# Routing stages: every second turned tile copied out of PSUM by VectorE instead of ScalarE

## The chip, the cores and the metric

The kernel runs on one core of a Trainium2 chip, as one launch. The metric is the device time of one execution in microseconds (us): 7914.09 as the median of three runs (7914.02 to 7919.87). The program's engines are named as in the profile: PE (TensorE), DVE (VectorE), ACT (ScalarE), POOL (GpSimd) and SP (SyncE, which only issues DMAs here). Each engine works through its own queue of instructions in order, and engines wait for each other through semaphores.

## The reference

A stack of four layers works on 6250 nodes of 256 features, in float32; every layer is a graph step and a feed-forward step, each behind a layer norm and added to `x`. Three of the feed-forward steps route every node to one or two of eight experts. Cut to what concerns the change:

```python
x = x + _L0_ffn_ref(_layernorm(x, axis=-1)[None], ...)   # one expert of eight per node, softmax weight, capacity 977
x = x + _L2_ffn_ref(_layernorm(x, axis=-1)[None], ...)   # the two best of eight, softmax weights
x = x + _L3_ffn_ref(_layernorm(x, axis=-1)[None], ...)   # the two best of eight, weight 1

# the routing part of each, with h the normalised rows
logits = h @ gate_w + gate_b                      # 6250 x 8
idx    = argmax or top_k(logits, 2)               # which experts
one_hot = jax.nn.one_hot(idx, E)
pos    = jnp.cumsum(one_hot, axis=0) ...          # the node's place in its expert's list
```

The other feed-forward step (`_L1_ffn_ref`) is a plain linear layer, and the graph steps (`_L0_gnn_ref` to `_L3_gnn_ref`) gather, weigh and sum rows along 100000 edges; the change does not touch them.

## The kernel before

The program is a sequence of stages, each in a `Phase` that ends with a barrier of all engines. The 6250 nodes are 49 tiles of 128 rows (`NT`), the last with 106, and seven groups of seven tiles (`GROUP`). A group is cut into two parts, one of four tiles and one of three: `PARTS` has 14 of them, part 2n and part 2n+1 for group n. So part 4 is tiles 14 to 17, part 5 is 18 to 20, part 6 is 21 to 24, and so on: the four-tile part of a group with an even number begins with an even tile, that of a group with an odd number with an odd one.

Two functions make a routing stage. `front` (called r0 in the text, tiles named `r_...` in the rows) is run once, for the first feed-forward step; `front_by_tile` (r2 in the text, also `r_...` in the rows, with other line numbers) is run twice, in the third and the fourth layer. Both hold, for each engine, a queue that is written out by hand in Python loops; no scheduler moves anything. What they do with a tile `t` of part `c`:

- ACT makes the normalised row tile (`normalise`, through `normalised`, L492), three tiles ahead (`LEAD`).
- PE turns it: two transposes of 128x128 into one of two PSUM buffers, `p_x[t % 2]` (L2219 in `front`, L2470 in `front_by_tile`). The buffer must be empty again, so the turn of tile t waits for the copy of tile t-2.
- ACT copies the turned tile from PSUM to `xt` in SBUF (`copy`, L2175 and L2434). In `front_by_tile` `xt` lies in a spare part of `agg`, and so the rows call it `agg`.
- When all tiles of a part are copied, PE multiplies them by the gate's weights (`logits`, L2228 and L2479, 512 or 384 columns into `p_l`), ACT copies the result (`copy_logits`, L2182 and L2441), and PE turns it back, tile by tile, into `p_log` (`turn_logits`, L2237 and L2488).
- When both parts of group n are there, DVE chooses: it adds the bias (`score`, L2292 and L2550), finds the best expert, in `front_by_tile` the second too, and makes counts (`cnt`) and running sums (`pre`, the scan L2304 and L2556, then the copy L2306 and L2558). The text calls this the selection. PE then makes positions from them (`positions`, L2245 and L2246, L2496 and L2497), and DVE goes on with the second half: in `front` the place of every row (`over`, L2314, to `put`) and its weight (L2328), in `front_by_tile` the ranks (L2561, L2562) and two one-hot tiles `spot` (L2568).
- In `front` POOL then scatters the group's seven tiles to the experts' lists, one indirect DMA per tile (L2153). In `front_by_tile` SP stores the rows and loads the experts' weights meanwhile, and DVE, ACT and PE invert the lists after the seven groups.

The order on PE is fixed by one loop over the parts: turn the tiles of part c, then the logits of part c-1, then the turned logits of part c-2, and for even c from 4 on the positions of group c/2 - 2. So positions of group n stand behind the turns of part 2n+4, and the turned logits that start DVE's group n+1 stand behind the turns of part 2n+5.

Of the kernel before, what the change touches and what calls it, by code (L numbers as in the profile page):

```python
# [2076 lines left out]
def front(nc, g, name, w, bias, top2, softmax, prefetch, room_known=None):  # L2077
# [3 lines left out]
    with Phase(nc, name) as ph:  # L2081
# [28 lines left out]
        loaded, seq, tri_ready, ops = (ph.sem(n) for n in ("loaded", "seq", "tri_ready", "ops"))  # L2110
        normal, named, turned, copied, multiplied, taken = (
            ph.sem(n) for n in ("normal", "named", "turned", "copied", "multiplied", "taken"))
        logged, read = ph.sem("logged"), ph.sem("read")
# [9 lines left out]
        with nc.Block() as block:  # L2123
# [35 lines left out]
            def _(ac):  # L2159
# [11 lines left out]
                def copy(c, u, t):  # L2171
                    ac.wait_ge(turned, t + 1)
                    if u == 0 and c >= 2:
                        ac.wait_ge(logged, c - 1)
                    nc.scalar.activation(xt[:, c % 2, :, u * P:(u + 1) * P], p_x[t % 2][:, :, :], ACT.Identity).then_inc(copied, 1)  # L2175

# [14 lines left out]
                for c in range(len(PARTS) + 2):  # L2191
                    for u, t in enumerate(PARTS[c]) if c < len(PARTS) else ():
                        if t + LEAD < NT:
                            normalise(t + LEAD)
                        copy(c, u, t)
                    if 1 <= c <= len(PARTS):
                        copy_logits(c - 1)
                    if c < len(PARTS) and c % 2 == 0:
                        name_rows(c // 2)
                    if weigh_early and c >= 4 and c % 2 == 0:  # L2200
                        exps(c // 2 - 2)
# [8 lines left out]
            def _(pe):  # L2210
                mm = nc.tensor.matmul

                def turn(t):
                    n, u = divmod(t, GROUP)
                    pe.wait_ge(normal, t + 1)
                    if t >= 2:
                        pe.wait_ge(copied, t - 1)
                    for k in range(2):
                        last = nc.tensor.transpose(p_x[t % 2][:, k, :], row[:, n % NB, u, k * P:(k + 1) * P], g.ident[:, :])  # L2219
                    last.then_inc(turned, 1)  # L2220

                def logits(c):
                    n = len(PARTS[c]) * P
                    pe.wait_ge(copied, PARTS[c].stop)
                    if c >= 1:
                        pe.wait_ge(read, c)
                    for k in range(2):
                        last = mm(p_l[0:E, 0:n], wsb[:, k, :], xt[:, c % 2, k, 0:n], start=(k == 0), stop=(k == 1))  # L2228
                    last.then_inc(logged, 1)
# [32 lines left out]
            def _(dv):  # L2262
# [15 lines left out]
                def pick_first(out, scores, peak, last):  # L2278

                    ch.do(V.tensor_reduce(out=peak, in_=scores, axis=AX.X, op=ALU.max))  # L2280
                    ch.do(V.tensor_tensor(eq[:, :, :], scores, over_e(peak), ALU.is_equal))
                    ch.do(V.tensor_tensor(eq[:, :, :], eq[:, :, :], em[:, :, :], ALU.mult))
                    ch.do(V.tensor_reduce(out=pick[:, :], in_=eq[:, :, :], axis=AX.X, op=ALU.min))
                    ch.do(V.tensor_tensor(out, em[:, :, :], over_e(pick[:, :]), ALU.is_equal))
                    if last:
                        ch.do(V.tensor_tensor(out, out, over_e(valid[:, :]), ALU.mult))
                for n in range(NG):
                    s, last, gs = n % 2, n == NG - 1, tiles_of(n)
# [16 lines left out]
                    dv.wait_ge(chosen, n + 1)  # L2305
                    ch.do(V.tensor_copy(cnt[:, 1 - s, :, 0:1], pre[:, s, :, GROUP:GROUP + 1]))  # L2306
                    if weigh_early:
                        if n >= 1:
                            dv.wait_ge(weighed, n)
                        V.tensor_tensor(tmp[:, :, :], sc, over_e(best[:, gs]), ALU.subtract).then_inc(less, 1)  # L2310
# [14 lines left out]
                    if weigh_early:  # L2325
                        dv.wait_ge(exped, n + 1)
                        ch.do(V.tensor_reduce(out=total[:, gs], in_=tmp[:, :, :], axis=AX.X, op=ALU.add))
                        V.reciprocal(row[:, n % NB, :, D + 1:D + 2].rearrange("p t a -> p (t a)"), total[:, gs]).then_inc(weighed, 1)  # L2328
                if softmax and top2:
                    ch.do(V.tensor_tensor(gap[:, :], best2[:, :], best[:, :], ALU.subtract))  # L2330
# [13 lines left out]
def front_by_tile(nc, g, name, w, bias, softmax, prefetch):  # L2344

    K, NG, NR, NV = 2, NT // GROUP, 8, 2
    with Phase(nc, name) as ph:
# [30 lines left out]
        loaded, seq, tri_ready, ops = (ph.sem(n) for n in ("loaded", "seq", "tri_ready", "ops"))  # L2378
        normal, turned, copied, multiplied, taken, chosen, counted, ranked = (
            ph.sem(n) for n in ("normal", "turned", "copied", "multiplied", "taken", "chosen", "counted", "ranked"))  # L2380
        logged, read = ph.sem("logged"), ph.sem("read")
# [9 lines left out]
        with nc.Block() as block:  # L2391
# [31 lines left out]
            def _(ac):  # L2423
# [6 lines left out]
                def copy(c, u, t):  # L2430
                    ac.wait_ge(turned, t + 1)
                    if u == 0 and c >= 2:
                        ac.wait_ge(logged, c - 1)
                    nc.scalar.activation(xt[:, c % 2, :, u * P:(u + 1) * P], p_x[t % 2][:, :, :], ACT.Identity).then_inc(copied, 1)  # L2434

# [8 lines left out]
                for c in range(len(PARTS) + 1):  # L2444
                    for u, t in enumerate(PARTS[c]) if c < len(PARTS) else ():
                        if t + LEAD < NT:
                            normalise(t + LEAD)
                        copy(c, u, t)
                    if c >= 1:
# [12 lines left out]
            def _(pe):  # L2462
                mm = nc.tensor.matmul

                def turn(t):
                    pe.wait_ge(normal, t + 1)
                    if t >= 2:
                        pe.wait_ge(copied, t - 1)
                    for k in range(2):
# [3 lines left out]
                def logits(c):  # L2473
                    n = len(PARTS[c]) * P
                    pe.wait_ge(copied, PARTS[c].stop)
                    if c >= 1:
# [45 lines left out]
            def _(dv):  # L2522
# [14 lines left out]
                def pick_first(out, scores, peak, code, last):  # L2537
# [6 lines left out]
                    if last:  # L2544
                        ch.do(V.tensor_tensor(out, out, over_e(valid[:, :]), ALU.mult))
                for n in range(NG):
                    s, last, gs = n % 2, n == NG - 1, tiles_of(n)
# [9 lines left out]
                    dv.wait_ge(chosen, n + 1)  # L2557
                    ch.do(V.tensor_copy(cnt[:, 1 - s, :, 0:1], pre[:, s, :, GROUP:GROUP + 1]))  # L2558
                    dv.wait_ge(counted, n + 1)
                    for k, chosen_one in enumerate((first, second)):  # L2560
# [6 lines left out]
                    for k in range(K):  # L2567
                        V.tensor_tensor(spot[:, k * NT + n * GROUP:k * NT + (n + 1) * GROUP, :], g.iota[:, :].unsqueeze(1).to_broadcast([P, GROUP, P]),  # L2568
                                        within[:, k, gs].unsqueeze(2).to_broadcast([P, GROUP, P]), ALU.is_equal).then_inc(spotted, 1)
                ch.do(V.tensor_scalar(tile_i[:, :, :], rank_i[:, :, :], 7, None, ALU.arith_shift_right))  # L2570
                ch.do(V.tensor_copy(tile[:, :, :], tile_i[:, :, :]))
# [1206 lines left out]
```

## Time and profile before

| | |
|---|---|
| median of three runs | 7914.09 us (7914.02 to 7919.87) |
| the profiled execution | 7913.66 us, of which its span 7911.9 us |
| busy, share of the span | PE 5111.1 us (65%), PE's weight loads 3931.8 (50%), DVE 3606.8 (46%), ACT 3204.7 (41%), POOL 4675.6 (59%) |
| mean granted clock of PE | 0.754 of full speed |
| HBM traffic | 91 GB/s over the span |
| ACT's copies of turned tiles | 49 in `front` (L2175), 98 in the two runs of `front_by_tile` (L2434), median 358 ns each |

The span is the time from the first to the last instruction; an engine's busy time is the union of its instructions. Most of the program is gather passes and experts. The page's chain of work that ended last covers only the final 60 us, so the routing stages have to be read by themselves, from their timelines.

### The profile page before, as it was taken

Reading aid. Unit: us, or ns where it says so; the run is one execution under the profiler, and the core shown is the slowest. Engines: PE = TensorE matmul, PEld = TensorE weight load, DVE = VectorE, ACT = ScalarE, POOL = GpSimd, SP = SyncE. Lnnn points to the kernel's source line nnn. Section 1 sums busy time; section 2 is a strip of 40 time slices with the busy share of each in tenths; the row PEclk is TensorE's granted clock in tenths of the full one; section 3 lists DMA queues with packets and bytes.
Section 4 is the critical chain, followed back from the end, with each engine's and each line's share of the span. In section 5 each row is a group of like instructions: output and inputs, shape, how many; then the busy total and the mean of one; then the engine's idle time right before and its main releaser. Section 6 shows DMA issues by size and latency. Waiting matters only on the chain. (4 is left out here: it accounts for less than half of the span.)

```text
span 7911.9 us, 115414 instructions
## 1 busy us (share of the span) xinstructions
PE 5111.1 (65%) x21923; PEld 3931.8 (50%) x21924; DVE 3606.8 (46%) x8810; ACT 3204.7 (41%) x8326; POOL 4675.6 (59%) x4875
## 2 busy tenths in 40 slices
PE   2679867777545555779734344566777566776796
PEld 1446545554434444469734344344555344555595
DVE  7634467777820000453500000456666566666533
ACT  2533244444343434433433333244444344445432
POOL 5033277777567777125277777677774777773253
PEclk8889977777777777789755555577778777777898
DMA  2432144444233333222311111344443344442324
GB/s 61 176 79 83 48 121 116 117 117 117 84 99 108 109 109 108 74 69 70 100 28 28 28 28 26 91 115 115 115 115 85 102 115 115 114 115 68 103 69 137
DMA packets 417890, 726.45 MB, mean 92 GB/s; under 512 B 129365, under 2 KB 278315, under 8 KB 414167
## 3 DMA queue, kind: packets, MB, share of 16 engines
q0 software_dynamic: 208256, 503.58, 23.5%
q1 hardware_dynamic: 202475, 208.74, 8.5%
q10 hardware_dynamic: 6508, 8.01, 0.3%
q14 instruction: 555, 4.55, 0.2%
q8 instruction: 96, 1.57, 0.1%
HBM read 596.63 MB, written 123.54 MB: 91 GB/s over the span
## 5 line engine op out<-in xcount | busy, mean ns | idle before, releaser
L1017 POOL DMA_INDIRECT g_rows<-table,src_idx x2326 | 2214.0, 952 | 710.0 <-issue 709.1
L1292 PE MATMUL g_p_win<-g_rows,g_hot 128*128 128x264 f32 (+1 forms) x4704 | 1507.4, 478 | 45.8 <-issue 42.8
L1292 PEld LDWEIGHTS g_p_win<-g_rows,g_hot 128*128 128x128 f32 x4704 | 1072.8, 239 | 308.6 <-issue 95.4
L1182 ACT ACTIVATE g_hot<-iota,near 128x128 f32<-128x128 f32 x2352 | 720.6, 386 | 423.7 <-PE g_p_win L1292 377.5
L1017 POOL DMA_INDIRECT g2p_rows<-rows,src_idx x771 | 734.8, 953 | 235.3 <-issue 235.3
L1017 POOL DMA_INDIRECT gcnp_rows<-table,src_idx x771 | 733.4, 951 | 235.5 <-issue 235.5
L1098 DVE TENSOR_TENSOR g_rows<-g_rows,g_p_w 128x1792 f32<-128x1792 f32 x336 | 679.0, 2021 | 27.0 <-ACT g_rows L1210 2.7
L1201 ACT ACTIVATE g_resets_f<-fwd_reset 128x112 f32 (+3 forms) x168 | 54.9, 327 | 1162.4 <-DVE g_b L1069 1047.2
L1249 PE MATMUL g_p_turn<-slide,g_a 128*8 128x128 f32 (+1 forms) x168 | 57.7, 344 | 711.9 <-DVE g_a L1057 711.9
L1105 DVE TENSOR_TENSOR agg<-agg,g2p_p_out 128x256 f32 x112 | 42.1, 418 | 941.0 <-PE g2p_p_out L1254 941.0
L1105 DVE TENSOR_TENSOR agg<-agg,gcnp_p_out 128x64 f32 x112 | 20.3, 221 | 955.5 <-PE gcnp_p_out L1254 955.5
L1292 PE MATMUL g2p_p_win<-g2p_rows,g2p_hot 128*128 128x256 f32 x1568 | 421.9, 435 | 33.1 <-DMA g2p_rows<-rows,src_idx 33.1
L1254 PE MATMUL gcnp_p_out<-gcnp_win,gcnp_moved 128*128 128x64 f32 x224 | 62.1, 433 | 562.4 <-DMA gcnp_rows<-table,src_idx 562.1
L3014 PE MATMUL e_p_h<-e_xt,e_w1c 128*128 128x128 f32 x3360 | 413.3, 277 | 1.5 <-DVE e_xt L3057 1.5
L1292 PEld LDWEIGHTS g2p_p_win<-g2p_rows,g2p_hot 128*128 128x128 f32 x1568 | 358.4, 229 | 102.7 <-issue 33.5
L2982 POOL DMA_INDIRECT back<-e_y,goes x210 | 213.5, 1017 | 316.5 <-DVE e_y L3063 312.5
L3021 PE MATMUL e_p_y<-e_w2s,e_ht 128*128 x1680 | 397.3, 379 | 1.2 <-ACT e_ht L3034 1.2
L1254 PE MATMUL g2p_p_out<-g2p_win,g2p_moved 128*128 128x256 f32 x224 | 114.8, 667 | 437.5 <-DMA g2p_rows<-rows,src_idx 437.0
L3014 PEld LDWEIGHTS e_p_h<-e_xt,e_w1c 128*128 128x128 f32 x3360 | 395.6, 193 | 2.3 <-DVE e_xt L3057 2.2
L2978 POOL DMA_INDIRECT e_xin<-rows,token x210 | 209.1, 996 | 313.2 <-SPq L2968 244.2
L3034 ACT ACTIVATE e_ht<-e_p_h,e_b1t 128x128 f32<-128x128 f32 x840 | 240.0, 369 | 338.5 <-PE e_p_h L3014 337.8
L1249 PEld LDWEIGHTS g_p_turn<-slide,g_a 128*8 128x8 f32 (+1 forms) x168 | 14.8, 88 | 723.2 <-issue 723.2
(837 smaller groups left out, 10737.1 us busy)
## 6 DMA issues: line engine op xcount, KB each, us to landing
g_stage<-table SPq DMA_DIRECT2D x3328, 1.0 KB
g_rows<-table,src_idx POOLq DMA_INDIRECT x2326
g2p_stage<-rows SPq DMA_DIRECT2D x1664, 1.0 KB
gcnp_stage<-table SPq DMA_DIRECT2D x1664, 0.2 KB
back<-agg SPq DMA_DIRECT2D x7, 1792.0 KB, 34.9
rows<-r_row SPq DMA_DIRECT2D x98, 128.0 KB, 4.2
gcn_row_in<-back SPq DMA_DIRECT2D x14, 896.0 KB, 7.3
c_row<-back SPq DMA_DIRECT2D x14, 896.0 KB, 13.3
```

The lines of the kernel that those rows point to most:

```text
L1017: gp.indirect_dma_start(rows[:, s, j, 0:width + H], None, table, bass.IndirectOffsetOnAxis(g.src_idx[:, at:at + 1], 0)).then_inc(got[s], 16)
L1098: V.tensor_tensor(x, x, weight[:, js, :].unsqueeze(3).to_broadcast([P, HALF, H, C]), ALU.mult).then_inc(weighed, 1)
L1105: V.tensor_tensor(into, into, p_out[k][:, 0:W], ALU.add).then_inc(added, 1)
L1182: last = nc.scalar.activation(hot[:, j, :], g.iota[:, :], ACT.Square, scale=-1.0, bias=g.near[:, bass.ds(c * J + j, 1)])
L1249: nc.tensor.transpose(out, src, g.ident[0:rows_in, 0:rows_in]).then_inc(turned, 1)
L1254: last = nc.tensor.matmul(p_out[k][:, 0:W], moved[:, s % 2, k * P:(k + 1) * P], win[:, :], start=True, stop=True)
L1292: last = nc.tensor.matmul(p_win[:, 0:W], hot[:, j, :], rows[:, s, j, :], start=(j == 0), stop=(j == J - 1))
L2978: gp.indirect_dma_start(xin[:, i % AHEAD, :], None, g.rows, bass.IndirectOffsetOnAxis(g.token[:, i:i + 1], 0)).then_inc(x_in[i % AHEAD], 16)
L2982: gp.indirect_dma_start(g.back, bass.IndirectOffsetOnAxis(g.goes[:, i:i + 1], 0), y[:, i % AHEAD, :], None, bounds_check=BACK - 1, oob_is_ ...
L3014: last = nc.tensor.matmul(p_h[s % 2][:, b, :], w1c[:, s % 2, k * F + b * P:k * F + (b + 1) * P], xt[:, s % 2, k, :], start=(k == 0), stop= ...
L3021: last = nc.tensor.matmul(p_y[s % 2][:, :], ht[:, s % 2, b, :], w2s[:, of(at), b * D:(b + 1) * D].rearrange("p a f -> p (a f)"), start=(b ...
L3034: last = nc.scalar.activation(ht[:, s % 2, b, :], p_h[s % 2][:, b, :], ACT.Gelu, bias=b1t[:, of(at), b:b + 1].rearrange("p a f -> p (a f)"))
```

## The change

In both functions the copies of even tiles stay on ACT and those of odd tiles go to DVE. The semaphore `copied` becomes two, one for each kind, and PE waits for the right one. The core of the diff in `front_by_tile` (that in `front` is the same, with its own lines; there the first copies of a group come before the `weigh_early` work):

```diff
+        copied = [ph.sem(f"copied{s}") for s in range(2)]
...
-                    nc.scalar.activation(xt[:, c % 2, :, u * P:(u + 1) * P], p_x[t % 2][:, :, :], ACT.Identity).then_inc(copied, 1)
+                    nc.scalar.activation(xt[:, c % 2, :, u * P:(u + 1) * P], p_x[t % 2][:, :, :], ACT.Identity).then_inc(copied[0], 1)
...
-                        copy(c, u, t)
+                        if t % 2 == 0:
+                            copy(c, u, t)
...
                     if t >= 2:
-                        pe.wait_ge(copied, t - 1)
+                        pe.wait_ge(copied[t % 2], t // 2)
...
-                    pe.wait_ge(copied, PARTS[c].stop)
+                    for s in range(2):
+                        pe.wait_ge(copied[s], len(range(s, PARTS[c].stop, 2)))
...
+                def copy(c):
+                    for u, t in enumerate(PARTS[c]):
+                        if t % 2:
+                            dv.wait_ge(turned, t + 1)
+                            if c >= 2:
+                                dv.wait_ge(logged, c - 1)
+                            V.tensor_copy(xt[:, c % 2, :, u * P:(u + 1) * P], p_x[1][:, :, :]).then_inc(copied[1], 1)
+
+                for c in range(4):
+                    copy(c)
                 for n in range(NG):
...
                     ch.do(V.tensor_copy(cnt[:, 1 - s, :, 0:1], pre[:, s, :, GROUP:GROUP + 1]))
+                    if 2 * n + 4 < len(PARTS):
+                        copy(2 * n + 4)
                     dv.wait_ge(counted, n + 1)
...
+                    if 2 * n + 5 < len(PARTS):
+                        copy(2 * n + 5)
```

So DVE copies the odd tiles of parts 0 to 3 before its first group, those of part 2n+4 between the selection of group n and its wait for the positions, and those of part 2n+5 behind the second half of group n: 7 copies first, then 17 within groups 0 to 4, none in groups 5 and 6.

On DVE in `front_by_tile`, second group (n = 1), from the last copy of the selection on, this stood before (`eq` to `spot` are the second half, `score` begins the next group):

```order
L2558 COPY r_28715_cnt<-r_28715_pre 128x8
L2561 TENSOR_TENSOR r_28715_eq<-r_28715_first,r_28715_p_pos 128x56
L2562 TENSOR_REDUCE r_28715_rank<-r_28715_eq 128x7
L2561 TENSOR_TENSOR r_28715_eq<-r_28715_second,r_28715_p_pos 128x56
L2562 TENSOR_REDUCE r_28715_rank<-r_28715_eq 128x7
L2564 CAST r_28715_rank_i<-r_28715_rank 128x2x7
L2565 TENSOR_SCALAR r_28715_within_i<-r_28715_rank_i 128x2x7
L2566 CAST r_28715_within<-r_28715_within_i 128x2x7
L2568 TENSOR_TENSOR r_28715_spot<-iota,r_28715_within 128x896 x2
L2550 TENSOR_TENSOR r_28715_score<-r_28715_p_log,r_28715_gb 128x56
```

Now it reads, in the same place:

```order
L2587 COPY r_28744_cnt<-r_28744_pre 128x8
L2571 COPY agg<-r_28744_p_x 128x2x128 x2
L2592 TENSOR_TENSOR r_28744_eq<-r_28744_first,r_28744_p_pos 128x56
L2593 TENSOR_REDUCE r_28744_rank<-r_28744_eq 128x7
L2592 TENSOR_TENSOR r_28744_eq<-r_28744_second,r_28744_p_pos 128x56
L2593 TENSOR_REDUCE r_28744_rank<-r_28744_eq 128x7
L2595 CAST r_28744_rank_i<-r_28744_rank 128x2x7
L2596 TENSOR_SCALAR r_28744_within_i<-r_28744_rank_i 128x2x7
L2597 CAST r_28744_within<-r_28744_within_i 128x2x7
L2599 TENSOR_TENSOR r_28744_spot<-iota,r_28744_within 128x896 x2
L2571 COPY agg<-r_28744_p_x 128x2x128 x2
L2579 TENSOR_TENSOR r_28744_score<-r_28744_p_log,r_28744_gb 128x56
```

Two copies stand between the counts and the first use of the positions, and two more between the one-hot tiles and the next group's bias.

On PE the rows of that place are the same as before; after the change they read so (part 4's turns are the x8, since a turn is two transposes; `p_l` the logits of part 3, `p_log` the turned logits of part 2, `p_pos` the positions of group 0, and then part 5's turns):

```order
L2488 MATMUL r_28744_p_x<-slide,r_28744_row 128x128 x8
L2498 MATMUL r_28744_p_l<-agg,r_28744_wsb 8x384 x2
L2507 MATMUL r_28744_p_log<-slide,agg 128x8 x4
L2515 MATMUL r_28744_p_pos<-r_28744_cnt,r_28744_tri 128x56
L2516 MATMUL r_28744_p_pos<-r_28744_pre,ones 128x56
L2488 MATMUL r_28744_p_x<-slide,r_28744_row 128x128 x6
L2498 MATMUL r_28744_p_l<-agg,r_28744_wsb 8x512 x2
L2507 MATMUL r_28744_p_log<-slide,agg 128x8 x3
```

Nothing moved on PE; what it waits for before a turn and before the logits is another engine for odd tiles.

## Rows read from the trace of the kernel before

**Rows 1.** Busy us (instructions) of PE, PEld, DVE, ACT, POOL; clock; DMA share, GB/s.
```profile
3380.00:3388.00 8.00, 5.33 (x26) 2.13 (x24) 6.67 (x24) 2.04 (x5) 0.00 (x0) 1.00 0.10 33
7331.00:7360.00 29.00, 23.96 (x117) 10.59 (x116) 22.46 (x84) 23.53 (x59) 0.00 (x0) 1.00 0.80 258
```

**Rows 2.** Timeline of DVE, first r2: start us, us, engine, line, work [idle before].
```profile
3359.34 0.21 DVE L2550 TENSOR_TENSOR r_score<-r_p_log,r_gb 128x56 f32<-128x56 f32 x1
...
3362.62 0.29 DVE L2556 TENSOR_TENSOR_SCAN r_pre<-r_mask,r_cnt 128x64 f32<-128x64 f32 x1
3362.95 0.17 DVE L2558 COPY r_cnt<-r_pre 128x8 f32<-128x8 f32 x1
3363.74 0.21 DVE L2561 TENSOR_TENSOR r_eq<-r_first,r_p_pos 128x56 f32<-128x56 f32 x1 [0.61 <-PE r_p_pos L2497]
...
3367.36 0.21 DVE L2550 TENSOR_TENSOR r_score<-r_p_log,r_gb 128x56 f32<-128x56 f32 x1
```

**Rows 3.** Timeline of PE in the same pass.
```profile
3360.91 0.41 PE L2470 MATMUL r_p_x<-slide,r_row 128*128 128x128 f32 x2 [0.35 <-ACT agg L2434]
3361.25 1.46 PE L2479 MATMUL r_p_l<-agg,r_wsb 128*8 128x384 f32 x4
...
3362.98 0.43 PE L2496 MATMUL r_p_pos<-r_cnt,r_tri 128*128 128x56 f32 x2
...
3363.47 0.61 PE L2470 MATMUL r_p_x<-slide,r_row 128*128 128x128 f32 x4
3364.43 0.41 PE L2470 MATMUL r_p_x<-slide,r_row 128*128 128x128 f32 x2 [0.35 <-ACT agg L2434]
3364.76 1.88 PE L2479 MATMUL r_p_l<-agg,r_wsb 128*8 128x512 f32 x4
3366.58 0.35 PE L2488 MATMUL r_p_log<-slide,agg 8*128 8x8 f32 x3
```

**Rows 4.** Timeline of ACT in the same pass: a copy and the next row tile.
```profile
3359.65 0.36 ACT L2434 ACTIVATE agg<-r_p_x 128x256 f32<-128x256 f32 x1
3359.92 0.58 ACT L492 ACTIVATE r_row<-x,shift,rstd 128x256 f32<-128x256 f32 x1
```

**Rows 5.** Timeline of DVE in the experts' stage behind r2: its copy out of PSUM.
```profile
3453.22 0.42 DVE L3057 COPY e_xt<-e_p_x 128x256 f32<-128x256 f32 x1 [5.55 <-PE e_p_x L3005]
3453.56 0.68 DVE L3052 COPY e_w1c<-agg 128x1024 f32 x1
```

**Rows 6.** Timeline of DVE in r0, one group.
```profile
422.52 0.22 DVE L2292 TENSOR_TENSOR r_score<-r_p_log,r_gb 128x56 f32<-128x56 f32 x1 [1.10 <-PE r_p_log L2237]
...
424.65 0.18 DVE L2306 COPY r_cnt<-r_pre 128x8 f32<-128x8 f32 x1
...
427.24 0.22 DVE L2314 TENSOR_SCALAR r_over<-r_p_pos 128x56 f32<-128x56 f32 x1 [2.16 <-PE r_p_pos L2246]
...
428.94 0.20 DVE L2328 RECIPROCAL agg<-r_total 128x7 f32<-128x7 f32 x1
430.53 0.22 DVE L2292 TENSOR_TENSOR r_score<-r_p_log,r_gb 128x56 f32<-128x56 f32 x1 [1.39 <-PE r_p_log L2237]
```

**Rows 7.** Timeline of POOL in r0: the first and the last of 49 scatters.
```profile
404.74 1.04 POOL L2153 DMA_INDIRECT expert_rows<-agg,r_put  x1 [26.21 <-ACT agg L492]
...
466.54 0.97 POOL L2153 DMA_INDIRECT expert_rows<-agg,r_put  x1 [0.30 <-issue]
```

**Rows 8.** Timeline of PE in r0, r2, r0, a gather; last a stretch as in rows 1.
```profile
385.39 3.58 PE L2228 MATMUL r_p_l<-r_xt,r_wsb 128*8 128x512 f32 x4
3387.01 0.43 PE L2496 MATMUL r_p_pos<-r_cnt,r_tri 128*128 128x56 f32 x2 [1.77 <-DVE r_pre L2556]
445.56 0.67 PE L2245 MATMUL r_p_pos<-r_cnt,r_tri 128*128 128x56 f32 x2 [3.90 <-DVE r_pre L2304]
1139.87 0.37 PE L1249 MATMUL g_p_turn<-slide,g_a 128*16 128x128 f32 x1 [3.58 <-DVE g_a L1057]
1136.70:1146.80 10.10, 6.52 (x15) 4.26 (x16) 7.46 (x14) 3.53 (x10) 7.66 (x9) 0.50 0.44 125
```

More of the change, by code:

```diff
@@ L2110, in front @@
         loaded, seq, tri_ready, ops = (ph.sem(n) for n in ("loaded", "seq", "tri_ready", "ops"))
-        normal, named, turned, copied, multiplied, taken = (
-            ph.sem(n) for n in ("normal", "named", "turned", "copied", "multiplied", "taken"))
+        normal, named, turned, multiplied, taken = (ph.sem(n) for n in ("normal", "named", "turned", "multiplied", "taken"))
+        copied = [ph.sem(f"copied{s}") for s in range(2)]
         logged, read = ph.sem("logged"), ph.sem("read")
@@ L2378, in front_by_tile @@
         loaded, seq, tri_ready, ops = (ph.sem(n) for n in ("loaded", "seq", "tri_ready", "ops"))
-        normal, turned, copied, multiplied, taken, chosen, counted, ranked = (
-            ph.sem(n) for n in ("normal", "turned", "copied", "multiplied", "taken", "chosen", "counted", "ranked"))
+        copied = [ph.sem(f"copied{s}") for s in range(2)]
+        normal, turned, multiplied, taken, chosen, counted, ranked = (
+            ph.sem(n) for n in ("normal", "turned", "multiplied", "taken", "chosen", "counted", "ranked"))
         logged, read = ph.sem("logged"), ph.sem("read")
@@ L2433, in copy @@
                         ac.wait_ge(logged, c - 1)
-                    nc.scalar.activation(xt[:, c % 2, :, u * P:(u + 1) * P], p_x[t % 2][:, :, :], ACT.Identity).then_inc(copied, 1)
+                    nc.scalar.activation(xt[:, c % 2, :, u * P:(u + 1) * P], p_x[t % 2][:, :, :], ACT.Identity).then_inc(copied[0], 1)
                 def copy_logits(c):
@@ L2447, in _ @@
                             normalise(t + LEAD)
-                        copy(c, u, t)
+                        if t % 2 == 0:
+                            copy(c, u, t)
                     if c >= 1:
@@ L2467, in turn @@
                     if t >= 2:
-                        pe.wait_ge(copied, t - 1)
+                        pe.wait_ge(copied[t % 2], t // 2)
                     for k in range(2):
@@ L2474, in logits @@
                     n = len(PARTS[c]) * P
-                    pe.wait_ge(copied, PARTS[c].stop)
+                    for s in range(2):
+                        pe.wait_ge(copied[s], len(range(s, PARTS[c].stop, 2)))
                     if c >= 1:
@@ L2545, in pick_first, with copy @@
                         ch.do(V.tensor_tensor(out, out, over_e(valid[:, :]), ALU.mult))
+                def copy(c):
+                    for u, t in enumerate(PARTS[c]):
+                        if t % 2:
+                            dv.wait_ge(turned, t + 1)
+                            if c >= 2:
+                                dv.wait_ge(logged, c - 1)
+                            V.tensor_copy(xt[:, c % 2, :, u * P:(u + 1) * P], p_x[1][:, :, :]).then_inc(copied[1], 1)
+                for c in range(4):
+                    copy(c)
                 for n in range(NG):
@@ L2558, in _ @@
                     ch.do(V.tensor_copy(cnt[:, 1 - s, :, 0:1], pre[:, s, :, GROUP:GROUP + 1]))
+                    if 2 * n + 4 < len(PARTS):
+                        copy(2 * n + 4)
                     dv.wait_ge(counted, n + 1)
@@ L2569, in _ @@
                                         within[:, k, gs].unsqueeze(2).to_broadcast([P, GROUP, P]), ALU.is_equal).then_inc(spotted, 1)
+                    if 2 * n + 5 < len(PARTS):
+                        copy(2 * n + 5)
                 ch.do(V.tensor_scalar(tile_i[:, :, :], rank_i[:, :, :], 7, None, ALU.arith_shift_right))
```

## The prediction

> **What bounds the kernel now.** I read first the busy time by stretch, then the timelines of VectorE, PE (TensorE), ScalarE and GpSimd inside the three routing stages, the only ones that the change touches: r0 (`front`) early in the program and two runs of r2 (`front_by_tile`), in the middle and near the end. Each ends in a barrier of all engines, so what a stage loses the program loses. In the middle of r2, PE, VectorE and ScalarE are busy 83, 77 and 81% of the time, PE at its full clock [rows 1]. No engine there has a large reserve. VectorE's pass over a group of seven tiles tells why the stage moves as it does [rows 2]: it adds the bias at 3359.34, has its counts ready at 3362.95 + 0.17 = 3363.12, waits until PE has made the positions (3363.74), and takes the next group at 3367.36. That is 3.78 of selection, a hole of 0.62, 3.62 of ranks and one-hot tiles: 8.02 us, of which VectorE idles 0.62. ScalarE copies a turned tile in 0.27 us of its queue (3359.65 to 3359.92) [rows 4]. Routing r0 is different: GpSimd's 49 scatters run from 404.74 to 466.54 with hardly a gap, 61.8 / 48 = 1.29 us each or 9.0 per group [rows 7], and VectorE waits more than it works.
>
> **What the change does, part by part.** *Removed from ScalarE:* 24 of the 49 copies, 24 x 0.27 = 6.5 us of its queue per stage. *Added to VectorE:* 24 copies of the same shape. The same copy stands in the experts' stage: 0.42 us from start to end, 0.34 from one start to the next instruction's [rows 5]. Seven of them come before the first group, when VectorE has nothing else; 17 are spread over the first five groups: two after each group's counts (the four-tile part), one or two after its second half (the three-tile part).
>
> The price is not the 17 x 0.34 = 5.8 us but whom they wait for. PE's order is unchanged: it turns the tiles of part c, then makes the logits of part c-1, turns the logits of c-2, and, for even c, makes the positions that VectorE is waiting for. In a four-tile part the second odd tile takes the PSUM buffer of the first odd tile, so PE stands until VectorE has copied that one. VectorE copies it only after its selection. So the hole of 0.62, in which PE had already run ahead, becomes a full chain: copy 0.42, handing over to PE 0.07 (as the scan, which ends at 3362.62 + 0.29 = 3362.91, hands over to PE's positions at 3362.98), and then what PE does from the last turn to the positions, 3360.91 to VectorE's 3363.74 = 2.83 [rows 2, 3]. Together 3.32 where the part is even, odd, even, odd; where it is odd, even, odd, even one more turn lies in it, 0.2 (two turns take 0.61, one 0.41 [rows 3]): 3.52.
>
> After the second half comes the three-tile part. With an even first tile its one odd tile is copied for 0.34, and PE, which needs no copy of this part, has the next logits turned at 3366.58 + 0.35 = 3366.93, 3.2 after VectorE's 3363.74 and so within VectorE's 3.62 + 0.34. With an odd first tile PE stands again for the second odd tile: copy 0.42, 0.07, then last turn, logits and turned logits, 3364.43 to 3366.93, and 0.14 to VectorE: 2.64 [rows 3]; that is 3.13 more, where VectorE used to go on at once.
>
> The five groups that do this are, by the parity of the part's first tile, three even and two odd. Per r2 stage: 3 x (3.32 - 0.62 + 0.34) + 2 x (3.52 - 0.62 + 3.13) = 9.1 + 12.1 = **+21.2**. Against it, the first group starts earlier: seven of its first 14 tiles cost ScalarE nothing now, at most 7 x 0.27 = 1.9; PE's first logits, slow by themselves (below), stay in that path, so I take 1. At the full clock: **+20.2 per r2 stage**, with 19.3 to 21.2 as its ends.
>
> *The clock.* PE now stands still twice as long at a time. After its last logits it turns three tiles (0.41 + 2 x 0.2) and then waits out the rest of VectorE's 3.78 + 0.42 + 0.2 of handing over: some 3.6 us. What such a wait did elsewhere in the trace: after 1.77 us idle a pair of matmuls took 0.43, after 3.90 us the same form took 0.67, at the lower level of the clock; and in the gather, where PE stands 3.58 us in each turn, the whole stretch of 10.1 us behind it was granted 0.50, 1.2 GHz [rows 8]. 3.6 is nearest to 3.58, so I take the lower level for the chain behind the wait. Its price: the four logits matmuls take 3.58 at the lower level [rows 8] and 1.88 at the full one [rows 3], 1.90 times; the 1.46 of the three-tile logits so costs 1.3 more, and the other 1.37 of the 2.83 up to 0.67 / 0.43 = 1.56 times, 0.8 more: 2.1 per chain. Five first chains: 10.5. The two second chains (1.88 of logits: 1.7 and 0.4 more) follow a like wait, but the clock may have risen before it, and I take half of 4.2. Sum **+12.6 per r2 stage**; its ends are 0 (the clock holds) and 14.7 + 4.0, the latter if PE's 3.2 in the three even passes grows by 2.1 as well and shows beyond VectorE's 3.96 by 1.3 each.
>
> The Trainium skill's page "TensorE: Matmul & The Clock Gate", section "HAM oscillation — how this bites in real kernels", says that a loop whose every turn waits can fall to the half clock in every turn; the gather's stretch agrees, 0.50 over 10.1 us, and by that rule the sum would be the one with +12.6, without it the one with 0.
>
> *r0.* VectorE's pass has 2.31 of selection (422.52 to 424.65 + 0.18), 1.90 of second half (427.24 to 428.94 + 0.20), and from 427.24 to the next group 3.29 [rows 6]. With the holes above, GpSimd gets its next group 3.29 - 1.90 + 2.31 + 3.52 + 1.90 = 9.1 us after an even one and 3.13 + 2.31 + 3.32 + 1.90 = 10.7 after an odd one; four steps make 39.6 against GpSimd's 4 x 9.0 = 36.0. The last two groups have no copies and are early. So **+3.6**. PE's wait is shorter here (2.31 + 0.42 + 0.2 - 0.8 = 2.1), near the row of 1.77 at which the clock held; with some low stretches I take **+5**, with ends 0 (the earlier start is kept) and 3.6 + 7 x 2.1 = 18.
>
> *At nothing:* ScalarE's lighter queue (it stands behind PE's logits anyway); the rows and weights of r2, whose DMAs are over by 3388 (share 0.10) [rows 1], 65 us before the experts' first copy at 3453.22 [rows 5], so that a stage that gets longer only adds to their cover; one more semaphore per stage.
>
> **The sum:** 2 x (20.2 + 12.6) + 5 = +70.6. The profiled run has a span of 7911.9 and 1.8 outside it, 7913.7 in all, 0.4 under the median of 7914.1. So 7914.1 + 70.6, **7985 us**, +0.9%.
>
> **Rivals.**
> *The clock holds.* The same chains at 2.4 GHz: 2 x 20.2 + 3.6 = +44, 7958 us. For it: 1.77 us idle did no harm. Against: the gather.
> *The clock stays low all through.* 2 x (20.2 + 18.7) + 18 = +96, 8010 us. Against it: at the lower level PE works longer without a pause, and in r2 it did reach 1.00 behind a slow start [rows 1].
> *The copies fall into VectorE's hole (not slower).* If PE did not stand before VectorE's copies, for instance if they were turned and copied before the selection ends, the two copies (0.76) would nearly fit the 0.62, and 17 copies would cost 5 x 0.14 + 7 x 0.34 = 3.1 less 1 of earlier start: 2 x 2.1 - 1 = +3, 7917 us. It decides as soon as PE reaches the positions before VectorE has its counts. Against it: the order on both queues, which allows no other sequence.
> *The relief pays.* If ScalarE's queue alone set the pace of r2, 6.5 us per stage would go: 2 x 6.5 = 13, and 1 in r0, 7900 us, just within 0.2%. Against it: VectorE's 0.62 of idle in 8.02. The Trainium skill's page "TensorEngine Tiling (Array Packing)", section "PSUM Bottleneck", advises to use ScalarE and VectorE both to empty PSUM; by that rule this would be the outcome, and rows 2 speak against it here.
>
> **How the numbers follow.** Chances: the forecast 0.66, clock holds 0.20, clock low throughout 0.08, copies in the hole 0.05, relief 0.01. About 0.2%, 16 us, is what a measurement of this kernel can tell from no change. Slower is 0.66 + 0.20 + 0.08 = 0.94, same 0.05, faster 0.01. The range goes from 7950, under the case of the full clock, to 8004, most of the way to the low clock; outside are the two cases of no loss and half of the last slow one, with what I mis-sized in between.
>
> **What would show it.** In r2 after the change: VectorE's wait before the first ranks grows from 0.6 to 3 to 5.5 us in five groups, ended by PE's positions; PE waits some 3.6 us for VectorE's copy at a turn; groups alternate between about 11 to 13 and 14 to 18 us, and the last two take 8; the granted clock of that stretch falls from 1.00 to between 0.6 and 0.8. In r0 GpSimd shows gaps of 1 to 4 us before some groups. I am wrong if VectorE's copies start before its counts, if PE's wait is under 1 us, or if the clock stays at 1.00 there.

## The result, and the profile after

The changed kernel takes 8002.83 us (median of four runs, 7998.81 to 8005.66) beside 7914.3 us for the kernel before on the same chip: 1.011 times, with a 95% interval of 1.0092 to 1.0127. It is 88.5 us slower; the forecast was 70.6 slower, 7985 in a range of 7950 to 8004. The profiled execution has a span of 8003.7 us, 91.8 more than before, and a mean granted clock of 0.747.

Where the time went is read by laying VectorE's instructions of both traces side by side, from its first instruction in a routing stage to its first copy for the experts behind it (`e_b1t`):

| stage | before | after | longer by | forecast |
|---|---|---|---|---|
| r0 | 99.9 us | 115.1 us | 15.2 us | 5 |
| r2, first run | 123.4 | 157.9 | 34.5 | 32.8 |
| r2, second run | 121.4 | 153.8 | 32.5 | 32.8 |
| all other stages together | | | 9.6 | 0 |

The last row is no effect of the change that can be told. In the profiled executions of the experiments below the same stages, with the same code, came out between 8.2 us shorter and 6.4 us longer than in the trace of before; 9.6 lies a little outside that, and by the medians the row would be 6.

First the timeline of VectorE in the first run of r2, a group with an even number (n = 2); the answer to [rows 2]. Columns as there.

```profile
3391.72 0.21 DVE L2579 TENSOR_TENSOR r_score<-r_p_log,r_gb 128x56 f32<-128x56 f32 x1 [3.50 <-PE r_p_log L2507]
...
3395.33 0.17 DVE L2587 COPY r_cnt<-r_pre 128x8 f32<-128x8 f32 x1
3395.54 0.42 DVE L2571 COPY agg<-r_p_x 128x256 f32<-128x256 f32 x1
3396.81 0.42 DVE L2571 COPY agg<-r_p_x 128x256 f32<-128x256 f32 x1 [0.84 <-PE r_p_x L2488]
3400.39 0.21 DVE L2592 TENSOR_TENSOR r_eq<-r_first,r_p_pos 128x56 f32<-128x56 f32 x1 [3.16 <-PE r_p_pos L2516]
...
3404.02 0.41 DVE L2571 COPY agg<-r_p_x 128x256 f32<-128x256 f32 x1
3404.35 0.20 DVE L2579 TENSOR_TENSOR r_score<-r_p_log,r_gb 128x56 f32<-128x56 f32 x1
```

From one `score` to the next it is 12.63 us, where it was 8.02. The first copy starts 0.04 us after the counts' last copy ends (3395.33 + 0.17), as written in the queue; from its start to the positions it is 4.85 us, in which VectorE works 0.84. The hole that was 0.61 is now 0.84 and 3.16.

PE's timeline of the same group and of the next, an odd one (n = 3); the answer to [rows 3].

```profile
3396.11 0.66 PE L2488 MATMUL r_p_x<-slide,r_row 128*128 128x128 f32 x2 [2.83 <-DVE agg L2571]
3396.70 2.73 PE L2498 MATMUL r_p_l<-agg,r_wsb 128*8 128x384 f32 x4
3399.36 0.41 PE L2507 MATMUL r_p_log<-slide,agg 8*128 8x8 f32 x4
3399.70 0.43 PE L2515 MATMUL r_p_pos<-r_cnt,r_tri 128*128 128x56 f32 x2
...
3408.72 1.09 PE L2488 MATMUL r_p_x<-slide,r_row 128*128 128x128 f32 x4 [3.52 <-DVE agg L2571]
3409.74 2.73 PE L2498 MATMUL r_p_l<-agg,r_wsb 128*8 128x384 f32 x4
...
3417.80 0.66 PE L2488 MATMUL r_p_x<-slide,r_row 128*128 128x128 f32 x2 [3.78 <-DVE agg L2571]
3418.39 3.58 PE L2498 MATMUL r_p_l<-agg,r_wsb 128*8 128x512 f32 x4
3421.91 0.48 PE L2507 MATMUL r_p_log<-slide,agg 8*128 8x8 f32 x3
```

PE waits 2.83, 3.52 and 3.78 us for a copy of VectorE, where it waited 0.35 for ScalarE. Behind each wait the logits take 2.73 in place of 1.46, and 3.58 in place of 1.88: the lower level of the clock. The odd group has two such waits and takes 18.08 us. Four groups of the first run (the second to the fifth) and four of the second (the first to the fourth), in the columns of [rows 1]:

```profile
3373.19:3435.04 61.85, 39.02 (x132) 15.48 (x132) 32.46 (x110) 21.65 (x48) 0.00 (x0) 0.70 0.37 121
7391.62:7453.52 61.90, 38.78 (x133) 15.50 (x134) 32.45 (x110) 23.05 (x52) 0.00 (x0) 0.70 0.48 158
```

The clock is 0.70 where it was 1.00, VectorE is busy 52% of the time where it was 77 to 83%. The seven groups begin at 3359.18, 3373.19, 3391.72, 3404.35, 3422.43, 3435.04 and 3443.04: passes of 14.0, 18.5, 12.6, 18.1, 12.6 and 8.0 us.

In r0, GpSimd's scatters (the answer to [rows 7]; only those behind a gap, and the last):

```profile
405.74 1.04 POOL L2153 DMA_INDIRECT expert_rows<-agg,r_put  x1 [25.55 <-ACT agg L492]
...
419.48 0.97 POOL L2153 DMA_INDIRECT expert_rows<-agg,r_put  x1 [4.98 <-DVE agg L2342]
...
433.47 0.97 POOL L2153 DMA_INDIRECT expert_rows<-agg,r_put  x1 [5.34 <-DVE agg L2342]
...
444.13 0.97 POOL L2153 DMA_INDIRECT expert_rows<-agg,r_put  x1 [1.98 <-DVE agg L2342]
...
457.73 0.97 POOL L2153 DMA_INDIRECT expert_rows<-agg,r_put  x1 [4.95 <-DVE agg L2342]
...
483.33 0.97 POOL L2153 DMA_INDIRECT expert_rows<-agg,r_put  x1 [0.30 <-issue]
```

Four gaps, 17.25 us together where the usual spacing makes 4 x 0.30 = 1.2 of it: 16 us lost. And PE's rows there:

```profile
411.77 0.63 PE L2220 MATMUL r_p_x<-slide,agg 128*128 128x128 f32 x4 [2.16 <-DVE r_xt L2295]
412.33 2.45 PE L2230 MATMUL r_p_l<-r_xt,r_wsb 128*8 128x384 f32 x4
...
418.99 0.66 PE L2220 MATMUL r_p_x<-slide,agg 128*128 128x128 f32 x2 [1.79 <-DVE r_xt L2295]
419.59 3.51 PE L2230 MATMUL r_p_l<-r_xt,r_wsb 128*8 128x512 f32 x4
```

In r0 before, the same two kinds of logits read so:

```profile
403.95 0.41 PE L2219 MATMUL r_p_x<-slide,agg 128*128 128x128 f32 x2 [1.71 <-ACT r_xt L2175]
404.29 1.88 PE L2228 MATMUL r_p_l<-r_xt,r_wsb 128*8 128x512 f32 x4
...
408.79 1.46 PE L2228 MATMUL r_p_l<-r_xt,r_wsb 128*8 128x384 f32 x4
```

After the change the waits are as short as forecast, 2.16 and 1.79 us, but the logits behind them take 2.45 and 3.51, not 1.46 and 1.88. Ahead of the wait of 1.79 the clock was low already (the two turns at 416.13 take 1.07 us, at the full clock 0.61 to 0.66) and it stayed low. The forecast had let the clock hold in most of these places.

### The profile page after: what moved, and what is told of

Same layout as the page of the kernel before. It is cut to its first block and busy times, and to the rows that moved or that the text cites. A ratio compares the mean times of both kernels' runs of the same rounds, so it can differ in the third digit from the quotient of the medians.

```text
span 8003.7 us, 115448 instructions
## 1 busy us (share of the span) xinstructions
PE 5166.7 (65%) x21923; PEld 3954.3 (49%) x21924; DVE 3637.0 (45%) x8882; ACT 3186.8 (40%) x8254; POOL 4683.6 (59%) x4875
## 3 DMA queue, kind: packets, MB, share of 16 engines
q10 hardware_dynamic: 6508, 8.01, 0.3%
```

## The experiments

The theory is the forecast's: PE, in its fixed order, stands at a turn until VectorE has finished its selection and made the copy (the chains), and standing costs it the higher clock. The rivals: the copies cost VectorE time as such; or the chain alone makes the loss and the clock little of it; or most of r0's loss belongs to other stages. Times are medians; "before" is the kernel before on the same chip (7914.84 us for the first four runs, 7909.52 for the next four, 7916.5 for the last). The stages' figures are differences to the trace of before, read as in the table above.

**The change in r0 only** (e1). In `front_by_tile` every tile is owned by ScalarE again:

```diff
+        owner = lambda t: 0
-                        if t % 2 == 0:
+                        if owner(t) == 0:
                             copy(c, u, t)
-                        if t % 2:
+                        if owner(t) == 1:
                             dv.wait_ge(turned, t + 1)
```

> Only r0 has the change; both r2 stages copy every turned tile on ScalarE, as before. By the two traces r0 took about 15 us longer (POOL's last scatter 483.33 against 466.54, of which 1.66 came from stages ahead). If r0's loss is its own, the program takes 7914 + 15 = 7929 us, r2's passes stay at 8.0 us and POOL again shows four gaps that sum to some 16 us. If the forecast's r0 term was right and the trace of after caught an unlucky r0, it takes 7914 + 5 = 7919. If the 9 us that stages without the change drifted by come with any shift in time, 3 to 9 us more than either.

7933.66 us, 18.8 more than before (1.0024, interval 1.0014 to 1.0033). r0 is 14.6 longer, both r2 stages 0.8 and 0.9 shorter; POOL's gaps are 5.07, 5.15, 1.90 and 4.75. So r0's loss is its own, it repeats, and the forecast's 5 is wrong by 10.

**One copy per group in the same place, but one that PE need not wait for** (e2). VectorE owns the first seven odd tiles and the last odd tile of each four-tile part:

```diff
+        LAST_ODD = [max(t for t in PARTS[c] if t % 2) for c in range(4, len(PARTS), 2)]
+        owner = lambda t: t % 2 if t < 14 else int(t in LAST_ODD)
```

> VectorE makes the first seven odd copies and then one per group, the last odd tile of the four-tile part, in the same place of its queue as in the change (behind the counts, ahead of the ranks). PE takes that PSUM buffer again only behind the positions, so it need not stand for it. Theory (the cost is PE's wait for a copy that stands behind the selection): the copy of 0.34 to 0.42 falls into VectorE's hole of 0.62, passes stay at 8.0 us, the clock stays up, 7914 us (7911 to 7917). Rival (a copy in that place costs its length, or slows the engines around it): 5 x 0.34 x 2 = 3.4 us or more, 7918 and above. Rival (any wait of PE for VectorE drops the clock): some tens of us.

7915.64 us, 0.8 more (1.000, 0.9991 to 1.001). VectorE's timeline in r2, an even group:

```profile
3355.74 0.18 DVE L2595 COPY r_cnt<-r_pre 128x8 f32<-128x8 f32 x1
3355.95 0.42 DVE L2579 COPY agg<-r_p_x 128x256 f32<-128x256 f32 x1
3356.73 0.21 DVE L2600 TENSOR_TENSOR r_eq<-r_first,r_p_pos 128x56 f32<-128x56 f32 x1 [0.36 <-PE r_p_pos L2524]
```

The copy stands just where the change puts its copies, behind the counts, and lies in the hole: VectorE still waits 0.36 behind it. Odd passes take 8.01 us, even ones 8.22, where both took 8.02 (a stage's first pass aside: 8.34 here, 8.31 before). A copy in that place is not dear by itself; a copy that PE stands for is, as the next runs show.

**All 24 copies, earlier in VectorE's queue** (e3):

```diff
-                    pick_first(first[:, :, :], sc, best[:, gs], picks[:, 0, gs], last)
+                    pick_first(first[:, :, :], sc, best[:, gs], picks[:, 0, gs], last, lambda: copy(2 * n + 4, (0,)))
...
-                    if 2 * n + 4 < len(PARTS):
-                        copy(2 * n + 4)
+                    copy(2 * n + 4, (1,))
...
+                    copy(2 * n + 5, (0,))
                     ch.do(V.tensor_copy(rank_i[:, :, gs], rank[:, :, gs]))
...
+                    copy(2 * n + 5, (1,))
                     for k in range(K):
                         V.tensor_tensor(spot[:, k * NT + n * GROUP:k * NT + (n + 1) * GROUP, :],
...
-                    if 2 * n + 5 < len(PARTS):
-                        copy(2 * n + 5)
```

`(0,)` and `(1,)` are the part's first and second odd tile, and `pick_first` makes the copy it is given behind its third step.

> All 24 copies per stage stay on VectorE, but earlier in its queue: the four-tile part's first odd tile inside the selection, its second behind the counts; the three-tile part's odd tiles behind the ranks and ahead of the one-hot tiles (in r0 around the weight work). Theory (place, not amount): per r2 stage 3 x 0.68 + 2 x 1.02 - 1 = +3, r0 within 1, so 7920 us (7914 to 7926), passes 8.4 to 9.1 us, no wait of VectorE for positions over 1 us, clock 1.00 in the middle of r2. Rival (what costs is that VectorE does the copies at all, by PSUM or by its own time and the handing over): most of the 88 us stays, 7980 or more.

7923.76 us, 8.9 more (1.001, 1.000 to 1.0019); nine tenths of the loss are gone with the same work on VectorE. Even passes take 8.60 us, as expected, odd ones 11.8 where 9.1 was expected (one takes 10.3). PE's timeline in an odd group tells why:

```profile
3354.39 1.09 PE L2490 MATMUL r_p_x<-slide,r_row 128*128 128x128 f32 x4 [1.66 <-DVE agg L2576]
3355.41 2.59 PE L2500 MATMUL r_p_l<-agg,r_wsb 128*8 128x384 f32 x4
...
3360.52 0.41 PE L2490 MATMUL r_p_x<-slide,r_row 128*128 128x128 f32 x2 [1.14 <-DVE agg L2576]
3360.85 3.33 PE L2500 MATMUL r_p_l<-agg,r_wsb 128*8 128x512 f32 x4
```

There the first odd tile leads the part, PE waits 1.66 and later 1.14 us for VectorE, and both logits behind run at the lower clock, 2.59 and 3.33. In the pass of 10.3 the same wait of 1.66 (ended at 7356.32) left the clock up, with logits of 1.46 behind it, and only the later logits were slow (3.34).

**Earlier still in odd groups** (e7): the odd groups' first copy right behind the bias (in even groups it stays in `pick_first`), the three-tile part's first copy right behind the first rank.

```diff
                     dv.wait_ge(taken, n + 1)
+                    if s == 1:
+                        copy(2 * n + 4, (0,))
...
                         dv.wait_ge(ranked, K * n + k + 1)
+                        if k == 0:
+                            copy(2 * n + 5, (0,))
```

> As e3_early, where odd groups still took 11.8 us in place of 9.0, since PE stood 1.66 us for the first odd copy and 1.14 us for the three-tile part's, and was granted the lower clock behind each. Here the odd groups' first copy comes right behind the bias, and the three-tile part's first copy right behind the first rank. If those two waits and the clock behind them were the 2.8 us, odd passes fall to 8.9 to 9.2 and the time to 7914.8 + 2 x 3 = 7921 or a little under (2 x 2.8 x 2 = 11 less than e3_early by its profile, but not under 7915). If the clock falls at such waits anyway, passes stay at 11 to 12 and the time at 7924.

7916.81 us beside 7909.52, some 5 to 7 more (ratio 1.0006, 0.9997 to 1.0015): the stages by the trace are -2.5 in r0, +4.7 and +2.7 in r2, 4.9 together, where e3 had 13.2. VectorE's odd pass with all four copies in it:

```profile
3348.88 0.21 DVE L2586 TENSOR_TENSOR r_score<-r_p_log,r_gb 128x56 f32<-128x56 f32 x1
3349.12 0.42 DVE L2578 COPY agg<-r_p_x 128x256 f32<-128x256 f32 x1
...
3353.02 0.42 DVE L2578 COPY agg<-r_p_x 128x256 f32<-128x256 f32 x1
3353.52 0.21 DVE L2600 TENSOR_TENSOR r_eq<-r_first,r_p_pos 128x56 f32<-128x56 f32 x1
...
3354.10 0.42 DVE L2578 COPY agg<-r_p_x 128x256 f32<-128x256 f32 x1
...
3355.55 0.42 DVE L2578 COPY agg<-r_p_x 128x256 f32<-128x256 f32 x1
3357.89 0.20 DVE L2586 TENSOR_TENSOR r_score<-r_p_log,r_gb 128x56 f32<-128x56 f32 x1
```

9.01 us with four copies, 8.02 without: the second of them, behind the counts, is free (the positions are ready at its end), the other three cost 0.33 each. The four odd passes took 9.01, 9.21, 9.85 and 9.02, where e3 had 11.80, 11.81, 10.32 and 11.81; even ones took 8.7, but for one of 10.46, which had a clock of 0.67 and is looked at in the last section. Against before the sum is within what a measurement tells; that it is lower than in e3 rests on the stages and the passes.

**The change with PE kept busy** (e4). Ahead of each turn that waits for a VectorE copy of its own part PE multiplies the identity by itself, 14 times in r2, 8 times in r0:

```diff
                     for t in PARTS[c] if c < len(PARTS) else ():
+                        if c >= 4 and t % 2 and t - 2 in PARTS[c]:
+                            for _ in range(14):
+                                mm(p_inv[:, 0, 0:TILES], g.ident[:, :], g.ident[:, 0:TILES], start=True, stop=True)
                         turn(t)
```

> The change as it is, with idle matmuls on PE ahead of each turn that waits for a VectorE copy of the same part (14 in r2, 8 in r0, into a PSUM tile that is written afresh later). They add nothing to what is computed and should end before the copy comes. Theory (chain plus low clock): the clock stays at 1.00 in r2 and r0, a pass takes 11 us (even) and 14 us (odd) as worked out for the full clock, and the time is 7914 + 2 x 20.2 + 3.6 = 7958 us, up to 7967 with the drift of the other stages. Rival (the clock's share is small, the chains are longer for another reason): 7995 or more, passes 12.6 and 18. Rival (idle matmuls stand in the way): over 8003.

7963.21 us, 48.4 more than before (1.0059, 1.0043 to 1.0076) and so 40 less than the change, though PE has more to do. PE in an odd group, then a stretch of r2:

```profile
3362.62 3.27 PE L2527 MATMUL r_p_inv<-slide 128*128 128x105 f32 x28
3366.31 0.63 PE L2492 MATMUL r_p_x<-slide,r_row 128*128 128x128 f32 x4 [0.42 <-DVE agg L2578]
3366.86 1.46 PE L2502 MATMUL r_p_l<-agg,r_wsb 128*8 128x384 f32 x4
```

```profile
3361.92:3412.57 50.65, 44.63 (x300) 31.05 (x300) 32.48 (x111) 20.79 (x47) 0.00 (x0) 1.00 0.45 149
```

The same turn waits for the same copy, but the clock is 1.00 and the logits take 1.46. Passes are 11.24 (even) and 14.08 us (odd); the forecast's sums for the full clock are 8.02 + 3.04 = 11.06 and 8.02 + 6.03 = 14.05. Each r2 stage is 20.5 longer than before (forecast 20.2), r0 6.2.

**The first chain alone and the second alone.** VectorE makes the first seven odd copies and then those of the four-tile parts only (e5; in e6 `range(5, len(PARTS), 2)`, those of the three-tile parts only):

```diff
+        owner = lambda t: t % 2 if t < 14 or any(t in PARTS[c] for c in range(4, len(PARTS), 2)) else 0
```

> VectorE copies the first seven odd tiles and then those of the four-tile parts, in the place that the change gives them; ScalarE copies all tiles of the three-tile parts. So each of five groups has the first chain and none the second. At the full clock that is 5 x 3.0 - 1 = 14 us per r2 stage; with the low clock as the trace of after has it (even passes 12.6, of which 0.34 is the second copy) passes of 12.3 in even groups and 12.5 to 13.3 in odd ones, +21 to +23 per r2 stage, and some +8 in r0: 7914.8 + 50 to 54 = 7965 to 7969. If the first chain alone did not drop the clock: 7914.8 + 2 x 14 + 2 = 7945. If the second chain made most of the loss: 7935 or less.

> VectorE copies the first seven odd tiles and then those of the three-tile parts, behind the second half of a group as in the change; ScalarE copies all tiles of the four-tile parts. No group has the first chain. Even groups pay one copy (0.34), odd ones the second chain (3.13 at the full clock, up to 5 with the low one): 3 x 0.34 + 2 x 3.13 - 1 = +6.3 per r2 stage, up to +10; r0 within 2. So 7927 to 7937 us. With the four-tile run it should add up to the change's +88 (50 to 54 and 13 to 22, and the two r0 parts); if the two together give far less, the second chain is dear only where the first has slowed PE.

e5 takes 7971.21 us, 61.7 more than before (1.008, 1.0064 to 1.0095); r0 8.9, r2 27.6 and 25.3. e6 takes 7938.05, 28.5 more (1.0036, 1.0023 to 1.0049); r0 0.3, r2 12.9 and 11.8. The first chain makes the larger part of the loss, as expected, but both halves are somewhat dearer than expected. The two sum to 90.2, near the change's 88.5, though by stages that is chance: in r2 they overlap (27.6 + 12.9 = 40.5 against 34.5), in r0 they reinforce each other (9.2 against 15.2). e5's even passes show one such overlap, 13.28 us where the change has 12.63 with a copy more on VectorE. PE and VectorE there:

```profile
3385.25 1.87 PE L2493 MATMUL r_p_x<-slide,r_row 128*128 128x128 f32 x6
3387.05 2.90 PE L2504 MATMUL r_p_l<-agg,r_wsb 128*8 128x512 f32 x4
```

```profile
3390.27 0.22 DVE L2585 TENSOR_TENSOR r_score<-r_p_log,r_gb 128x56 f32<-128x56 f32 x1 [1.07 <-PE r_p_log L2513]
```

In this pass the clock is low for longer: the logits of the four-tile part take 2.90, not 1.88, and VectorE waits 1.07 for them. In the change the clock had risen by then (1.88 at 3401.49). What the low clock costs depends on which of PE's instructions it meets, and so such prices don't add.

**Relief without a wait** (e8, e9). VectorE makes the seven copies ahead of its first group and no others; in e9 PE also multiplies idly at each stage's start, 8 times in r2 and 7 times in r0 (the second piece).

```diff
+        owner = lambda t: t % 2 if t < 14 else 0
...
+                for _ in range(8):
+                    mm(p_inv[:, 0, 0:TILES], g.ident[:, :], g.ident[:, 0:TILES], start=True, stop=True)
                 pe.wait_ge(loaded, 32)
```

> VectorE copies only the seven odd tiles of the first 14, before its first group, when it has nothing else to do; ScalarE copies all others. By the profile of e2_last_odd the first group starts 2.3 us earlier in r0 and 1.0 to 1.9 earlier in r2, and nothing behind it changes: -4 to -5 us, 7910, too little to be told for sure. If ScalarE was not what the first group waited for: 7915.

> As e8_first_seven, with 7 (r0) and 8 (r2) idle matmuls on PE at each routing stage's start, ahead of its wait for the gate's weights, into a PSUM tile that is written afresh later. PE stands there for 8 to 9 us, and the first logits then take 3.58 us at the lower clock in place of 1.88. If the idle matmuls lift the clock before those logits, each of the three stages begins its groups some 1.7 to 2 us earlier than in e8: 7914.8 - 4.2 - 5 to 6 = 7905 on a chip where before takes 7914.8 (ratio 0.9988). If the clock rises only later, as in e8: ratio 0.9995.

e8 takes 7905.28 beside 7909.52 us (0.9995, 0.9986 to 1.0004), e9 7910.01 beside 7916.5 (0.9992, 0.9983 to 1.0001). By the traces the three stages are 2.2 and 6.2 us shorter together. In e9 the idle matmuls worked in r0 and in the second r2, where the first logits took 1.88 (at 385.8 and 7319.72) in place of 3.58; in the first r2 they still took 3.41. Without idle matmuls the first logits of a stage took between 2.33 and 3.58 in the traces of all runs, so some of such a gain comes and goes by itself. Neither run can be told from before by its time: behind the first group VectorE's passes in r2 stay at 8.0 us, so there was little to win for ScalarE's relief.

## Why the prediction was right, and where it was not

*The mechanism held.* PE's fixed order puts the positions behind turns that wait for copies, and VectorE makes these copies only behind its selection. e2, e3 and e7 show that neither the place behind the counts nor the number of copies is the cause, but that PE stands for them: the forecast's third rival, copies in the hole, comes near as soon as PE stands little for them (0.8 more in e2, where it waits for none of the five; 5 to 7 in e7, where it waits 1.00 us at most).

*The chains at the full clock* were forecast at 20.2 per r2 stage and measured at 20.5 twice (e4), with the passes right to 0.2 us. For the 0.14 us that the forecast set between the turned logits and VectorE's next step it gives no row; after the change it is 0.04 (3421.91 + 0.48 = 3422.39 to 3422.43), which changes the sum by 0.2 per stage.

*The clock in r2* was forecast at 12.6 per stage. Between e4 and the change it is 34.5 - 20.5 = 14.0 and 32.5 - 20.5 = 12.0. The sum is right, its parts are not, and that they cancel is luck: an even pass lost 12.62 - 11.24 = 1.4 where 2.1 was set, an odd one 4.0 to 4.5 where 3.15 was. What the first chain holds beside the logits was priced too high (0.8; the positions took 0.43 at 3399.70, as at the full clock); and the second chain's logits run wholly at the lower clock (3.58 at 3418.39), where I took half. One even pass, the first of the first run, lost 2.8.

*r0 is the term that was mis-sized:* 5 was taken, 15.2 measured (14.6 in e1). The step that failed is the sentence that a wait of 2.1 is near the row of 1.77 at which the clock held. In r0 the logits behind waits of 2.16, 1.79, 2.38 and 1.93 us ran mostly or wholly at the lower level, 2.45, 3.51, 2.47 and 3.13. With the idle matmuls (e4) r0 costs 6.2, so the low clock makes at least 9 of the 15. At least, since e4 keeps one slow stretch that no chain makes: in the first pass the logits behind a wait of 1.71 us for ScalarE took 3.24, after the change 3.10, before 1.88. A smaller part is that the first pass of r0 was 9.27 us before (397.21 to 406.48), not 8.02, so that its step of 9.1 was 1.25 short; in e4 that step of GpSimd is 12.33, with the slow stretch in it, and the next three are 10.86, 9.19 and 10.86, against 10.7, 9.1 and 10.7 worked out. The bound of 18 held; the value between the bounds was chosen by one row.

The Trainium skill's page "TensorE: Matmul & The Clock Gate" has, beside the section that the prediction cites, one called "A second HAM failure mode: psum-queue depth-cycling": it tells of a kernel whose matmul groups were parted by many small idle times over the PSUM queue, and in which the clock swung as well. r0's waits for VectorE of 1.5 to 2.4 us and most of e3's of 1.66 and 1.14 agree with it. By it r0 would have been set at its upper end, 18, and the forecast, as an estimate, at 7914.1 + 2 x 32.8 + 18, some 7998.

*The signs.* VectorE's wait for the positions was to be 3 to 5.5 us in five groups: 3.79, 4.22, 3.16, 3.77 and 3.16. PE was to wait some 3.6 for VectorE's copy: 2.6 to 3.8. Passes of 11 to 13 and 14 to 18: 12.6 (the first 14.0) and 18.1 to 18.5, so both a little over; the last ones 8. Clock 0.6 to 0.8: 0.70. GpSimd's gaps of 1 to 4 us in r0: 2.0 to 5.3, the sign that was most off.

*The rest.* The three stages make 82.2 of the 88.5 us. The other 6 cannot be assigned: single executions differ by more in stages that have the same code. The median of 8002.83 lies 1.2 us under the upper end of the range, 8004, and two of the four runs (8005.47 and 8005.66) lie above it. With r0 too low by 10 and 6 unassigned, that the time still falls inside is in part luck. The rival that the clock holds (7958) is excluded by the run that holds it, 7963 in e4; the one that it stays low throughout (8010) lies near the time, but not by its own mechanism, since the clock does rise again in each pass (positions of 0.43 at 3399.70 and 3412.92, in an even pass and an odd one).

## What to carry to other kernels

Before a copy is moved to a less busy engine, look where it will stand in that engine's queue and who stands for it: in three stages of 17 such copies each the loss was 88 us with the copies behind the selection and behind the second half, and some 5 to 7, which a measurement can hardly tell from none, with the same copies moved up so that PE waits 1.00 us at most for them. Here PE was one step ahead of VectorE, and it lost that step as soon as its buffer was freed only by VectorE, which at that point was to wait for PE. Where PE begins to wait, price the wait twice, once as time and once as the slower clock for what comes behind it, and give the second a wide range: r0 came near its upper bound (15.2 of 18), the clock's part of r2 to two thirds or three quarters of it (12.0 and 14.0 of 18.7).

## What the runs showed of the hardware

The length of a single wait did not tell whether PE's clock would fall. In r2 before, waits of 0.35 to 0.66 us left it at 1.00 and so did one of 1.77; after the change the logits were at the lower level behind 2.16 and 1.79 (r0), in e3 behind 1.66 and 1.14 in three of four odd passes, while in the fourth 1.66 left the clock up. In e7 it even fell behind 0.66 and 0.63:

```profile
3358.41 0.41 PE L2492 MATMUL r_p_x<-slide,r_row 128*128 128x128 f32 x2 [0.66 <-ACT agg L2455]
3359.45 0.41 PE L2492 MATMUL r_p_x<-slide,r_row 128*128 128x128 f32 x2 [0.63 <-DVE agg L2578]
3359.79 2.58 PE L2502 MATMUL r_p_l<-agg,r_wsb 128*8 128x384 f32 x4
```

And in r0 the same wait of 1.71 us for ScalarE was followed by logits of 1.88 before (404.29) and in e2, e3, e6, e7 and e9, but of 3.10 after (405.29), 3.34 in e1, 3.24 in e4 and 3.18 in e8. In e8 PE's instructions and waits over the 9 us ahead of it are those of before, to 0.01 us:

```profile
403.63 0.66 PE L2222 MATMUL r_p_x<-slide,agg 128*128 128x128 f32 x2 [1.71 <-ACT r_xt L2177]
404.22 3.18 PE L2233 MATMUL r_p_l<-r_xt,r_wsb 128*8 128x512 f32 x4
```

What decides between them stays open. Idle matmuls of 3.27 us, which left a wait of 0.4 to 0.7 us, kept the clock at 1.00 through the five groups, which took 11 and 14 us each, in both r2 stages.
